# First x tiles between Wv's chunks, xn stored in the V stage, three x places, repeated experts' gathers left out, routing at step 112

### Which function is being tuned?

```python
def _L0_attn_ref(x, Wq, bq, Wk, bk, Wv, bv):      # x here is xn
    Q = x @ Wq.T + bq;  K = x @ Wk.T + bk;  V = x @ Wv.T + bv
    attn = softmax((Q @ K.T) * D ** -0.5)          # D = 1024
    return attn @ V
def _L0_ffn_ref(x, gate_w, expert_w):              # 8 experts, top 1
    chosen = argmax(x @ gate_w.T)
    return x + expert_w[chosen] @ x
xn = layernorm(x)                                  # x: 8 x 4096 x 1024, float32
out = x + attn_ref(xn) + ffn_ref(xn)
```

### Which lines change?

The first V products begin with two tiles instead of four, and x tiles 3 and 4 are loaded after Wv's chunks 1 and 4. xn, which the expert gathers read, is stored from xnb in the V stage instead of being computed a second time and stored in the loop. The second pass of logits has three x places instead of two, 4 units before the loop instead of 8, none in steps -20 to -3, then 1.1 units a step instead of 0.625 before step 0 and 1.25 after it. The bias vectors vb and cq are copied by ScalarE instead of VectorE. Routing starts at step 112 instead of 90, the first expert job at step 126 instead of 104, and jobs are 3.25 steps apart instead of 4. A tile whose expert is that of the tile before gets weight row indices above the bounds check, so that its weight gather moves nothing and the weights already in place are used.

```diff
--- before.py
+++ after.py
@@ -22,23 +22,22 @@
 NP = 16 * NB
 LEAD = 20
 NX = 39
-C0 = 104
-R0 = 90
+R0 = 112
+C0 = R0 + 14
+SKIP = 65536.0
 ROUTE_AT = {R0 + s: k for k, s in enumerate((0, 2, 3, 4, 5, 6, 7, 9))}
-PRE = 8
-G0 = -16
+PRE = 4
+G0 = -2
 
 
 def half(n):
 
-    return 2 * C0 + 1 + 8 * n
+    return 2 * C0 + 1 + 13 * n // 2
 
 
 def units_before(c):
 
-    if c <= 0:
-        return PRE + max(0, c - G0) * 5 // 8
-    return min(4 * NT, units_before(0) + c * 5 // 4)
+    return min(4 * NT, PRE + max(0, c - G0) * 11 // 10)
 
 
 def early(i):
@@ -51,12 +50,11 @@
 H1_AT = {half(n) + 4: n for n in range(NX)}
 BASE_AT = {c + 1: u // 4 for c in range(G0, NP)
            for u in range(units_before(c), units_before(c + 1)) if u % 4 == 3}
-BASE_AT[-LEAD] = 1
 LAST = max(NP, half(NX - 1) // 2 + 6)
 
-GROUPS = [(i,) for i in range(4)] + [(i, i + 1) for i in range(4, NT, 2)]
-STAT_AFTER = {2: 4, 3: 5, 4: 6, 5: 7}
-STAT_AFTER.update({i: i // 2 + 5 for i in range(6, NT - 6, 2)})
+GROUPS = [(i,) for i in range(6)] + [(i, i + 1) for i in range(6, NT, 2)]
+STAT_AFTER = {1: 4, 2: 5, 3: 6, 4: 7, 5: 8}
+STAT_AFTER.update({i: i // 2 + 6 for i in range(6, NT - 6, 2)})
 
 
 def sub_step(b, k):
@@ -124,8 +122,7 @@
     px1 = at("px1", [128, 3 * D], F32, RB + 49152)
     G1 = at("G1", [128, 3 * D], F32, ZB)
     G2 = at("G2", [128, 4 * D], F32, ZB + 12288)
-    px = at("px", [128, 2 * D], F32, ZB)
-    xn2 = at("xn2", [128, 2 * D], BF16, ZB + 8192)
+    px = at("px", [128, 3 * D], F32, ZB)
 
     rc = at("rc_s", [128, 288], F32, ZB)
     tri = at("tri_s", [128, 256], BF16, ZB + 1152)
@@ -220,8 +217,7 @@
         a_rstd = sem("a_rstd")
         p_nmr = sem("p_nmr")
         a_xnb = sem("a_xnb")
-        a_xn2 = sem("a_xn2")
-        st_xnb = [sem(f"st_xnb{p}") for p in range(2)]
+        st_xnb = [sem(f"st_xnb{p}") for p in range(4)]
         t_tp = sem("t_tp")
         a_xnT = sem("a_xnT")
         t_V = sem("t_V")
@@ -234,7 +230,7 @@
         t_M = sem("t_M")
         a_M = sem("a_M")
         t_vb = sem("t_vb")
-        v_vb = sem("v_vb")
+        a_vb = sem("a_vb")
         t_Q = sem("t_Q")
         a_Q = sem("a_Q")
         st_Q = [sem(f"st_Q{p}") for p in range(2)]
@@ -244,11 +240,11 @@
         ld_g2 = sem("ld_g2")
         ld_g7 = sem("ld_g7")
         v_g2 = sem("v_g2")
-        ld_rx = [sem(f"ld_rx{p}") for p in range(2)]
+        ld_rx = [sem(f"ld_rx{p}") for p in range(3)]
         v_rd = sem("v_rd")
         p_rs1 = sem("p_rs1")
         a_base = sem("a_base")
-        st_base = [sem(f"st_base{p}") for p in range(2)]
+        st_base = [sem(f"st_base{p}") for p in range(3)]
         ld_Qb = [sem(f"ld_Qb{p}") for p in range(2)]
         t_S = sem("t_S")
         a_S = sem("a_S")
@@ -298,8 +294,9 @@
             sy.dma_start(identb[:], idmb_h).then_inc(ld_id, 16)
             load_x(1)
             load_x(2)
+            sy.wait_ge(ld_wv[1], 16)
             load_x(3)
-            sy.wait_ge(ld_wv[5], 16)
+            sy.wait_ge(ld_wv[4], 16)
             load_x(4)
             sy.dma_start(bvb[:], bvb_h).then_inc(ld_bv, 16)
             load_x(5)
@@ -310,6 +307,8 @@
             def x_used(i):
 
                 sy.wait_ge(a_xnb, i + 1)
+                sy.dma_start(s_xnb[i * 128:(i + 1) * 128, :],
+                             xnb[:, (i % 4) * D:(i % 4 + 1) * D]).then_inc(st_xnb[i % 4], 16)
                 if early(i):
                     sy.wait_ge(v_x, (i - 12) // 2 + 1)
 
@@ -341,6 +340,8 @@
                 if i == 5:
                     sy.wait_ge(t_tp, NT)
                     sy.wait_ge(v_V, NT)
+                    for p in range(4):
+                        sy.wait_ge(st_xnb[p], 16 * 8)
                     for k in range(3):
                         sy.dma_start(G2[:, k * D:(k + 1) * D],
                                      g_row(4 + k)).then_inc(ld_g2, 16)
@@ -349,9 +350,9 @@
 
 
             def load_rx(i):
-                p = i % 2
-                if i >= 2:
-                    sy.wait_ge(st_base[p], 16 * (i // 2))
+                p = i % 3
+                if i >= 3:
+                    sy.wait_ge(st_base[p], 16 * (i // 3))
                 sy.dma_start(px[:, p * D:(p + 1) * D],
                              x_h[i * 128:(i + 1) * 128, :]).then_inc(ld_rx[p], 16)
 
@@ -359,18 +360,19 @@
             sy.dma_start(G2[:, 3 * D:4 * D], g_row(7)).then_inc(ld_g7, 16)
             load_rx(0)
             load_rx(1)
+            sy.wait_ge(v_g2, 1)
+            load_rx(2)
             for i in range(NT):
-                p = i % 2
+                p = i % 3
                 sy.wait_ge(a_base, i + 1)
                 sy.dma_start(out_h[i * 128:(i + 1) * 128, :],
                              px[:, p * D:(p + 1) * D]).then_inc(st_base[p], 16)
-                sy.dma_start(s_xnb[i * 128:(i + 1) * 128, :],
-                             xn2[:, p * D:(p + 1) * D]).then_inc(st_xnb[p], 16)
-                if i + 2 < NT:
-                    load_rx(i + 2)
-            for p in range(2):
-                sy.wait_ge(st_base[p], 16 * 16)
-                sy.wait_ge(st_xnb[p], 16 * 16)
+                if i + 3 < NT:
+                    load_rx(i + 3)
+            for i in (NT - 3, NT - 2, NT - 1):
+                sy.wait_ge(st_base[i % 3], 16 * (i // 3 + 1))
+            for p in range(4):
+                sy.wait_ge(st_xnb[p], 16 * 8)
             sy.dma_start(rc[:], rc_h).then_inc(ld_rc, 16)
             sy.dma_start(tri[:], tri_h).then_inc(ld_rc, 16)
             sy.wait_ge(ld_z, 32)
@@ -392,12 +394,12 @@
                 cs = slice(ts[0], ts[-1] + 1)
                 g.tensor_tensor(nmr[:, cs], nmean[:, cs], rstd[:, cs],
                                 op=Alu.mult).then_inc(p_nmr, 1)
-                if k >= 5:
-                    load_wqk(k - 5)
-                if k >= 15:
-                    if k == 15:
+                if k >= 6:
+                    load_wqk(k - 6)
+                if k >= 16:
+                    if k == 16:
                         g.wait_ge(v_gx, 1)
-                    load_wqk(k - 2)
+                    load_wqk(k - 3)
             g.tensor_scalar(rs1[:], rstd[:], 1.0, 1.0, op0=Alu.mult,
                             op1=Alu.add).then_inc(p_rs1, 1)
 
@@ -440,18 +442,26 @@
                 if scattered >= 2:
                     g.wait_ge(st_y[1], 16 * (scattered // 2))
 
+            def base_stored(i):
+                for k in (i - 2, i - 1, i):
+                    if k >= 0:
+                        g.wait_ge(st_base[k % 3], 16 * (k // 3 + 1))
+
             def add_out(b, q):
                 i = 2 * b + q
                 g.wait_ge(a_O, i + 1)
                 g.dma_start(out_h[i * 128:(i + 1) * 128, :], stag[:, q * D:(q + 1) * D],
                             accum_op=Alu.add).then_inc(st_out, 16)
 
+            w_rows = g.to_reg(E * 256 - 1)
+
             def gather_w(n, h):
                 if n >= 1:
                     g.wait_ge(t_H, 2 * (n - 1) + h + 1)
                 g.indirect_dma_start(
                     We[:, h * 4096:(h + 1) * 4096], None,
-                    s_W, bass.IndirectOffsetOnAxis(widx[:, 2 * n + h:2 * n + h + 1], 0)
+                    s_W, bass.IndirectOffsetOnAxis(widx[:, 2 * n + h:2 * n + h + 1], 0),
+                    bounds_check=w_rows, oob_is_err=False
                 ).then_inc(ld_w[h], 16)
 
             def gather_x(n):
@@ -483,16 +493,15 @@
                     cast_w(n)
                 if c == R0 + 10:
                     g.wait_ge(v_perm, 1)
-                    for p in range(2):
-                        g.wait_ge(st_xnb[p], 16 * 16)
+                    for p in range(4):
+                        g.wait_ge(st_xnb[p], 16 * 8)
                     g.wait_ge(ld_z, 32)
                     gather_x(0)
                     g.wait_ge(v_perm, 2)
                     g.wait_ge(cw, 16 * 32)
                     gather_w(0, 0)
                     gather_w(0, 1)
-                    for p in range(2):
-                        g.wait_ge(st_base[p], 16 * 16)
+                    base_stored(NT - 1)
                 for h in (2 * c - 1, 2 * c):
                     if h in T_AT and T_AT[h] + 1 < NX:
                         gather_x(T_AT[h] + 1)
@@ -506,8 +515,7 @@
                         scattered += 1
                 if c % 16 == 0 and 16 <= c <= NP:
                     b = c // 16 - 1
-                    for p in range(2):
-                        g.wait_ge(st_base[p], 16 * (b + 1))
+                    base_stored(2 * b + 1)
                     all_scattered()
                     add_out(b, 0)
                     add_out(b, 1)
@@ -596,13 +604,6 @@
 
             for i in range(1, NT):
                 pass1(i)
-                if i == 9:
-
-                    v.wait_ge(t_vb, 1)
-                    v.tensor_copy(vb[:], pM[:, 0:9])
-                    v.drain()
-                    v.tensor_scalar(cq[:], pM[:, 16:48], vb[:, 8:9], None,
-                                    op0=Alu.add).then_inc(v_vb, 1)
 
             v.wait_ge(ld_g2, 48)
```

(59 more changed lines are left out.)

### Where does the old version spend its time?

One profiled execution on the slowest core, in us unless ns is written; L12 is line 12 of the kernel. 1 busy time (PEld: TensorE's weight loads), 2 busy tenths in 40 slices (PEclk: granted clock), 3 DMA queues, 4 the chain that ended last, 5 costly groups with the idle time before them and its releaser, 6 DMA issues.

```text
span 1514.1 us, 24841 instructions; the slowest of 8 cores (1492.8 to 1514.1 us)
## 1 busy us (share of the span) xinstructions
PE 1370.4 (91%) x8902; PEld 843.4 (56%) x9042; DVE 769.0 (51%) x1111; ACT 608.2 (40%) x772; POOL 570.6 (38%) x523
## 2 busy tenths in 40 slices
PE   4799979998988888789978999999999999999984
PEld 2355444456655555556655666666666666666541
DVE  2687488847867686768774223232323222232300
ACT  3466213344443444345522434343434343434431
POOL 1002000001534344243434455555555454546572
PEclk9899979999999998889999999999999999999997
DMA  9566956643566866665422676676767676757786
GB/s 224 138 168 151 162 165 202 221 158 107 126 152 154 168 165 143 172 138 148 140 48 71 168 207 154 195 173 192 198 174 189 177 187 173 202 155 182 193 218 158
DMA packets 58616, 250.45 MB, mean 165 GB/s; under 512 B 7584, under 2 KB 7968, under 8 KB 47968
## 3 DMA queue, kind: packets, MB, share of 16 engines
q0 software_dynamic: 29056, 152.32, 44.4%
q1 hardware_dynamic: 25408, 81.86, 16.6%
q10 hardware_dynamic: 4032, 14.68, 2.9%
HBM read 202.17 MB, written 87.29 MB: 191 GB/s over the span
## 4 chain that ended last, share of the span: by engine, by line
PE 62%; DMA 15%; DVE 9%; ACT 6%; DVEq 4%; issue 3%; POOL 1%; ACTq 1%; SPq 0%; POOLq 0%
PE pO L1081 19%; PE pS L1066 18%; DMA px<-x 8%; PE pE L1098 8%; PE pO L1050 5%; PE pO L982 5%; DVE dump L551 5%; DMA out<-px 3%; PE pS L982 2%; DVEq L639 2%; PE pS L1050 2%; ACT stag L934 2%; DVE run L640 1%; DMA out<-ye,perm 1%; ACT xn L875 1%
## 5 line engine op out<-in xcount | busy, mean ns | idle before, releaser
L1066 PE MATMUL pS<-Qb,xnT 128*128 128x256 bf16 x4096 | 495.3, 275 | 31.4 <-DVE run L640 29.1
L1081 PE MATMUL pO<-V,ring 128*128 128x512 bf16 x1960 | 484.3, 386 | 13.1 <-ACT stag L934 6.5
L1066 PEld LDWEIGHTS pS<-Qb,xnT 128*128 128x128 bf16 x4096 | 403.2, 99 | 138.2 <-issue 41.3
L640 DVE TENSOR_TENSOR run<-run,pS 128x512 f32<-128x512 f32 x240 | 165.1, 688 | 453.3 <-ACT ring L945 441.3
L945 ACT COPY ring<-pS 128x512 f32<-128x512 f32 x256 | 149.3, 584 | 538.0 <-PE pS L1066 532.1
L1081 PEld LDWEIGHTS pO<-V,ring 128*128 128x128 bf16 x2048 | 200.8, 99 | 222.1 <-issue 27.8
L551 DVE SCALAR_TENSOR_TENSOR dump<-px,nmean,G 128x1024 uint8<-128x1024 f32 x192 | 265.1, 1380 | 79.6 <-DMA px<-x 61.5
L425 POOL TENSOR_TENSOR acc<-acc,ring 128x512 f32<-128x512 f32 x112 | 157.2, 1403 | 265.8 <-ACT ring L957 265.4
L957 ACT ACTIVATE ring<-ring,cst_s 128x1024 bf16<-128x1024 f32 x128 | 147.5, 1153 | 25.9 <-DVE ring L662 25.9
L428 POOL TENSOR_TENSOR acc<-acc,ring 128x512 f32<-128x512 f32 x112 | 151.1, 1349 | 16.1
L662 DVE TENSOR_TENSOR ring<-ring,pM 128x1024 f32<-128x1024 f32 x128 | 154.7, 1213 | 4.1 <-issue 2.2
(11 more groups left out here) (126 smaller groups left out, 880.5 us busy)
## 6 DMA issues: line engine op xcount, KB each, us to landing
px<-x SPq DMA_DIRECT2D x64, 512.0 KB, 4.1
xin<-x SPq DMA_DIRECT2D x32, 512.0 KB, 4.6
s_W<-ewp POOLq DMA_DIRECT2D x32, 512.0 KB, 8.2
out<-px SPq DMA_DIRECT2D x32, 512.0 KB, 4.0
out<-stag POOLq DMA_DIRECT2D x32, 512.0 KB
s_xnb<-xn SPq DMA_DIRECT2D x32, 256.0 KB, 4.5
s_Q<-Qst ACTq DMA_DIRECT2D x14, 512.0 KB, 3.8
Qb<-s_Q ACTq DMA_DIRECT2D x14, 512.0 KB
```

The source lines that it names most:

```text
L640: v.tensor_tensor(run[:], run[:], ps, op=Alu.max).then_inc(v_max, 1)
L1066: mm = t.matmul(pS[:, o:o + 256], xnT4[:, 2 * k + kt, dc, :], Qb4[:, b % 2, dc, :], start=(dc == 0), stop=(dc == 7))
L1081: mm = t.matmul(pO[q][:, h * 512:(h + 1) * 512], ptile(c, kt, q), V3[:, 2 * k + kt, h * 512:(h + 1) * 512], start=(k + kt == 0), stop=(k = ...
```

### What were the times without the change?

| | before |
|---|---|
| time, median of 3 runs | 1527.95 us (1515.73 to 1529.67) |
| time of the profiled execution | 1515.71 us |
| its span, slowest of 8 cores | 1514.1 us (1492.8 to 1514.1) |
| granted TensorE clock, by core | 0.958 to 0.970 |
| TensorE busy | 1370.4 us, 91% |
| VectorE busy | 769.0 us, 51% |
| ScalarE busy | 608.2 us, 40% |
| GpSimd busy | 570.6 us, 38% |
| DMA traffic | 250.45 MB, mean 165 GB/s |
| HBM read, written | 202.17 MB, 87.29 MB |

### Did it help?

The edit saved 5.5% of the run time.

| | before | after |
|---|---|---|
| time, median | 1523.63 us (10 runs, 1513.84 to 1530.93) | 1438.97 us (10 runs, 1434.33 to 1462.07) |
| ratio, after to before | | 0.9454, 95% interval 0.9421 to 0.9487 |
| profiled execution | 1515.71 us | 1436.13 us |
| its span, slowest core | 1514.1 us | 1434.6 us |
| granted clock, by core | 0.958 to 0.970 | 0.977 to 0.979 |

What follows compares the result with a forecast made beforehand. The prediction took VectorE, not TensorE, to hold the attention loop. Its terms, 45 - 5 + 10 + 7 + 3 + 16 - 3 - 10 = 63 us off, from 1527.95 us with 1515.7 as second start, gave 1458 us, range 1430 to 1488.

Steps and rivals of the forecast that it cites:

- Its bound: Attention loop around the change: held by VectorE, not TensorE; 68.2 us for 16 steps in the logit part.
- the terms there: Up to the first P times V: scores alone 10 us, bias copy 7 and start 3 off, xn stores 10 back.
- the faster start: Start of the kernel: the faster start gives perhaps 3 us.
- the xn stores: V stage: 8 MB of xn stores enter and compete with the x and weight loads, costing 10 us.
- the scores alone: The 20 steps of scores alone, before the first P times V: they lose their logit units, 10 us less.
- 60 us for 16 steps: Logit part of the attention loop: about 60 us for 16 steps, 8 saved in each of 5.6 blocks, 45 us.
- the terms for these steps: First P times V to step 127: 45 us off, some 5 back for logits until step 111, 3 for routing.
- The bias copy: Before Q: moving the copy to ScalarE ends a 6.9 us wait, counted as 7 us off.
- The end: After the last attention step: with the last expert before step 256 one add remains, 16 us less.
- The gathers: Expert part: experts move but cost TensorE the same; their gathers weren't the limit, no term in the sum.
- Routing: Routing after the logits: one step nearer to the last logits, it costs 3 us.
- The rival that the prediction named: V stage: xn stores saturate DMA, V, weights and first logits slip, VectorE stalls through step 111: 1550 us; chance of slower 0.03.

### Why the prediction held, and which of its steps missed

The prediction was 1458 us (1430 to 1488) from 1527.95; measured were 1438.97 against 1523.63 us. Its bound was the right one, its sum of 63 us was 16 to 22 us short, and some of its terms missed, in both directions. Up to the first P times V the near hit is partly luck: the terms there come to 10 us off and 14.1 were measured, but the faster start and the xn stores together, forecast as 7 us more, came out as 7.9 less, and the scores alone, forecast as 10 less, as 3.7 more.

**Main cause: x came back too late in the logit part of the attention loop.** The prediction read there that VectorE, not TensorE, held the loop, by its work and by waiting for x in two places. The runs show it, and that it was the wait: a place took 14.8 us to come back in the median, and 20 us in one trip on the chain of before (two ScalarE passes 2.4, store 3.2, load 14.1), where the other place's units cover 11.1 us. VectorE waited 48.9 us for x in steps 16 to 79 of the slowest core, and not at all after. These steps took 267.5 us before and 229.1 after (medians of the cores); with only the third place undone 12.7 us came back, and with only the new schedule and lower rate of units the old kernel lost 15.5 of the 38.4 us. With three places and xn stored early, the old rate of 1.25 units cost only 1.8 us.

**The size of that gain was the first miss.** The prediction allowed 60 us for 16 steps, the changed kernel takes 56.8 to 57.7, close to the 56 that it gave as TensorE's own time. The 4 us that it kept above that bound, with VectorE at 2.8 us of work in a step of 3.5, did not come: TensorE was idle for 1.7 of 229.2 us. From the first P times V to step 127, the old kernel took 557.1 us with six experts (about 23 us of TensorE), the new one 481.6 with almost none: 52 us gained on the slowest cores (45 by the medians of the cores), routing's cost included, where the terms for these steps (45 off, 5 and 3 back) made 37. The prediction also named VectorE's 3.0 us a step and the wait for x side by side, without weighing them. It was the wait; the rate mattered only through it, as a slower rate gives x more time to come back.

**Scores alone: 10 us forecast, 3.7 us lost.** Leaving the units out of steps -20 to -3 is worth 5.8 us, as the old kernel with only the new schedule showed (45.7 to 39.9 us by the medians). But TensorE now comes there 17.8 us earlier (307.7 against 325.5 us), and VectorE doesn't: its first pass and the units ahead of the loop lasted until 321 us before, and last until 318 us after with 4 units fewer. TensorE waits 9.4 us for the first run maximum on the slowest core, and 0.9 us on one where Q ended later. The prediction added the gains ahead of the loop to this one as if they were independent.

**xn stores in the V stage: a cost of 10 us forecast, none seen in V itself.** In V the DMA share rose from 0.73 to 0.94, yet V's end came 7.9 us earlier. Behind V there are signs of a cost: in the M stage VectorE waited 16.6 to 22.9 us for x, by core, instead of 13.6 to 17.5, its first pass ended at 298 to 303 us as before (298 to 301) in spite of the earlier V, and on three of the eight cores M took 42 to 46 us instead of 38 to 41, with TensorE waiting up to 4.6 us for VectorE. No run took the stores out alone, and the order of the x loads changed too, so their price stays open. The 3 us forecast for the start came out as 7.9 (6.6 by the medians of the cores): V started on two tiles and TensorE's waits for the first xn fell from 27.2 to 18.7 us.

**The bias copy: 7 us forecast, Q took 10.2 us less.** The wait of 6.9 us is gone, and the clock over Q rose from 0.94 to 0.98. The Trainium skill, "TensorE: Matmul & The Clock Gate", section "HAM oscillation — how this bites in real kernels", says that waits for data send the array back to half clock and that the work after them then runs cold. The trace agrees, here and in steps 16 to 79 (0.92 with 13% idle, 1.00 with under 1%). Not every loss goes that way: in the changed kernel with the old rate of units, four cores had 0.96 in these steps with no wait over 0.7 us on the slowest of them, and no run says why.

**The end: 16 us forecast, 15.5 measured.** With the last expert before step 255, one scatter and one add remain behind the last attention step, 13.9 us instead of 29.4; the old kernel with only the new schedule gives the same (12.3 to 14.6 us).

**The gathers: the prediction said that they weren't the limit, and gave them no term.** That was true only of experts 4 steps apart: there leaving out the repeated weight gathers, as the only change to the old kernel, changed the time by 0.3% (ratio 0.9966). At 3.25 steps, with every gather moving again, the changed kernel takes 21 us more on the slowest core, 13.1 of them in waits for the weights. So leaving gathers out earns almost nothing by itself; it pays for the closer spacing, and without it more than the 15.5 us of the shorter end would have been lost again.

**Routing: 3 us forecast.** Steps 112 to 127 take 83.8 us, 27 more than a clean block of 56.9; with the old rate of 1.25 units a step, and so the logits ready 14 steps ahead of routing, they took 75 to 77. So starting to route right behind the last logits costs about 8 us, mostly TensorE's wait for the one-hot (10.7 us against 3.8 with the faster units).

The rival that the prediction named, that the xn stores would saturate the DMA engines and bring 1550 us, fell: the engines were at 0.98 for 100 us of V, and TensorE stayed busy all through.

### What carries over to other kernels?

Where a place is read, changed, stored and loaded again, add up the whole trip and compare it with the time that the other places cover; here 15 us in the median, and over 21 in one trip of ten, stood against 11. Taking xn out of the trip and giving one more place each brought about half of the gain, and thinning the work hardly mattered once both were there. Before counting a gain ahead of a meeting point of two engines, look for the second engine's time there: TensorE came to the scores 17.8 us earlier and had 5.8 us less stall to go through, but waited 9.4 us for VectorE, and 14.1 us were gained. A transfer that isn't the limit at one spacing can become it at the next: take a saving like the left-out gathers back under the new schedule, not only under the old one, to learn what it is worth.

### What did the runs show of the hardware?

TensorE was busy for all of 100 us of V at a clock of 1.00 beside DMA engines that were 98% busy. This is the stretch 60:160 after (columns: stretch, us, busy us of TensorE, its weight loads, VectorE, ScalarE and GpSimd, clock, DMA share, GB/s):

```profile
60.00:160.00 100.00, 100.00 (x658) 51.82 (x657) 79.73 (x125) 56.69 (x69) 13.00 (x32) 1.00 0.98 221
```

It moved 221 GB/s against 175 before in the same stretch at a share of 0.72. Single transfers can take much longer than their median: an x load for the first pass made VectorE wait 22.2 us right behind V, against 13.6 us for the longest such wait on the slowest core of before, and one x load in the loop of before took 14.1 us against a median of 4.1, near two adds to the output (issued at 512.81 us) and two weight casts (517.83 and 522.56) from GpSimd. The Trainium skill, "DMA: Bandwidth & Descriptors", section "Issuing engines are not separate DMA queues", says that DMAs started by different engines run on the same 16 DMA engines and interleave. The slow load beside GpSimd's transfers agrees with that, but no run moved those transfers away, so that they slowed it isn't shown.

A gather whose rows are left out by the bounds check still costs GpSimd its instruction and its packets: the count of packets stayed 58616, and those under 512 B rose by 7936 from 7584, which is 31 tiles times 256 rows, while 65 MB were not moved. The instruction takes 1028 ns instead of 959, but that goes with the bounds check and not with leaving rows out: with the check kept and every gather moving it took 1027 ns.

```profile
DMA packets 58616, 185.47 MB, mean 129 GB/s; under 512 B 15520, under 2 KB 15904, under 8 KB 55904
```
